# Two-layer cross-attention: the value products of a pair of batches in one burst

**Profiler page.** One profiled execution on the slowest core, in us unless ns is written; L12 is line 12 of the kernel. 1 busy time (PEld: TensorE's weight loads), 2 busy tenths in 40 slices (PEclk: granted clock), 3 DMA queues, 4 the chain that ended last, 5 costly groups with the idle time before them and its releaser, 6 DMA issues.

```text
span 253.0 us, 7469 instructions
## 1 busy us (share of the span) xinstructions
PE 225.8 (89%) x2424; PEld 172.2 (68%) x2424; DVE 160.1 (63%) x1261; ACT 157.7 (62%) x355; POOL 179.9 (71%) x230
## 2 busy tenths in 40 slices
PE   7888888999999999999999999998989898988741
PEld 7555576787778878788787778865656565755520
DVE  3456687676567865567675557767685757576620
ACT  3445667667678677676747667665656564746632
POOL 3599988879699796878857586867575757576601
PEclk9999999999999999999999999999999999999995
DMA  6404700000000000000000000010101010000000
GB/s 191 174 3 132 248 18 5 22 0 25 3 5 19 0 25 0 19 8 0 25 0 23 3 14 13 1 45 0 41 4 44 1 43 3 23 22 23 0 21 21
DMA packets 7525, 8.01 MB, mean 32 GB/s; under 512 B 1600, under 2 KB 6848, under 8 KB 7488
## 3 DMA queue, kind: packets, MB, share of 16 engines
q1 hardware_dynamic: 7200, 7.28, 8.8%
q10 hardware_dynamic: 288, 0.27, 0.4%
HBM read 4.53 MB, written 1.05 MB: 22 GB/s over the span
## 4 chain that ended last, share of the span: by engine, by line
PE 63%; DVE 19%; POOL 10%; issue 4%; ACT 2%; DMA 1%; POOLq 0%; DVEq 0%; ACTq 0%
PE S L205 12%; PE O L220 12%; PE E L234 10%; DVE t_sb L564 7%; POOL t_sb L668 6%; PE S L234 5%; DVE t_sb L562 5%; PE D L337 4%; PE D L329 3%; PE O L245 2%; PE D L289 2%; PE D L290 2%; DVE o_n L575 2%; PE D L320 2%; PE D L359 2%
## 5 line engine op out<-in xcount | busy, mean ns | idle before, releaser
L668 POOL TENSOR_TENSOR t_sb<-t_sb,mx 128x512 f32<-128x512 f32 x128 | 131.8, 1042 | 34.7 <-DVE t_sb L564 24.6
L431 ACT ACTIVATE p_sb<-E 128x512 f32<-128x512 f32 x96 | 57.3, 597 | 60.7 <-PE E L234 60.0
L564 DVE TENSOR_SCALAR_CACHE_REDUCE t_sb<-S 128x128 f32<-128x128 f32 x256 | 57.2, 286 | 28.2 <-PE S L205 28.2
L562 DVE CUSTOM_DVE_ANT_0 t_sb<-S,mb 128x128 f32<-128x128 f32 x256 | 57.1, 286 | 26.5 <-PE S L205 26.5
L234 PE MATMUL E<-ident,t_sb 128*128 128x128 f32 x384 | 60.6, 280 | 7.3 <-ACT p_sb L431 5.6
L234 PEld LDWEIGHTS E<-ident,t_sb 128*128 128x128 f32 x384 | 41.0, 141 | 37.5 <-issue 30.5
L205 PE MATMUL S<-kbd,q_sb 32*128 32x512 f32 x256 | 36.5, 640 | 0.0
L220 PE MATMUL O<-p_sb,v_aug 128*32 128x128 f32 x1024 | 34.6, 276 | 0.0
L220 PEld LDWEIGHTS O<-p_sb,v_aug 128*32 128x32 f32 x1024 | 26.0, 109 | 4.8 <-issue 2.7
L562 DVE DVE_READ_ACCUMULATOR2_ANT mx<- 128x1 f32 x256 | 21.3, 83 | 0.0
L564 DVE DVE_READ_ACCUMULATOR t_sb<-S 128x1 f32 x256 | 21.3, 83 | 0.0
(11 more groups left out here) (83 smaller groups left out, 330.9 us busy)
## 6 DMA issues: line engine op xcount, KB each, us to landing
kbd<-k_sb SPq DMA_DIRECT2D x60, 32.0 KB, 1.8
x_all<-in_x SPq DMA_DIRECT2D x8, 128.0 KB, 4.1
m_all<-in_mask SPq DMA_DIRECT2D x8, 128.0 KB, 4.2
cT<-in_ctxT SPq DMA_DIRECT2D x2, 512.0 KB, 5.6
out_dram<-y_out SPq DMA_DIRECT2D x8, 128.0 KB, 2.0
wT<-in_w SPq DMA_DIRECT2D x1, 640.0 KB, 5.6
rep<-in_rows ACTq DMA_DIRECT2D x1, 256.0 KB, 4.3
wT<-in_w SPq DMA_DIRECT2D x1, 256.0 KB, 3.0
```

The costliest lines, as they stand in the source:

```text
L431: A(p_sb[:, u % RP], turn_bank(r)[:], ACT.Exp).then_inc(s_exp, 1)
L562: last = V.tensor_tensor_reduce(t, s, mb[:, n % 2], 1.0, -3.4e38, ALU.add, ALU.max, top)
L564: last = V.tensor_scalar(t, s, 1.0, None, ALU.mult, ALU.max, accum_out=top)
L668: G_.tensor_tensor(t, t, mx[:, u % RT].unsqueeze(2).to_broadcast([128, UH, S]), ALU.subtract).then_inc(s_sub, 1)
```

**Timings so far.**

- time, median of 3 runs: 255.86 us (255.03 to 256.88)
- profiled execution: its time / its span: 254.95 us / 253.0 us
- TensorE busy (matmul): 225.8 us, 89%
- TensorE weight load busy: 172.2 us, 68%
- GpSimd busy: 179.9 us, 71%
- VectorE busy: 160.1 us, 63%
- ScalarE busy: 157.7 us, 62%
- chain that ended last: PE 63%, DVE 19%, POOL 10%, issue 4%, ACT 2%, DMA 1%
- matmul busy in 120 to 135 us (first layer): 15.00 of 15 us
- matmul busy in 210 to 240 us (second layer): 25.35 of 30 us

**Computes.**

```python
# layer 0, for tgt = x, memory = ctx, mask
t = layer_norm(tgt, g1, be1)
q, k, v = (heads(t @ W.T + b) for W, b in ((Wq, bq), (Wk, bk), (Wv, bv)))
p = softmax(q @ k.T / sqrt(8) + (1 - mask) * -1e9)
tgt = tgt + merge(p @ v) @ Wo.T + bo
tgt = tgt + (memory @ Wg.T + bg)
tgt = tgt + relu(layer_norm(tgt, g2, be2) @ W1.T + b1) @ W2.T + b2
# layer 1, query from layer 0, keys and values from ctx
p = softmax(heads(tgt @ Wq.T + bq) @ heads(ctx @ Wk.T + bk).T / sqrt(8))
y = layer_norm(merge(p @ heads(ctx @ Wv.T + bv)) @ Wo.T + bo + tgt, gamma, beta)
```

**Modification.** The values of both units of a group are computed together, at the end of the even step; one bank then holds 4 x 128 columns. Copy, turn, normalisation, turn back and output are done once per group, in the odd step, on twice the width. The buffers oT, rden and o_n double.

```diff
-        oT = sb("oT", [128, NT * VW])
-        rden = sb("rden", [128, NH])
-        o_n = sb("o_n", [128, NH, HD])
+        oT = sb("oT", [128, 2 * NT * VW])
+        rden = sb("rden", [128, 2 * NH])
+        o_n = sb("o_n", [128, 2, NH, HD])
 # TensorE
-            def values(n):
-                G, b = divmod(n, 2)
-                pe.wait_ge(s_exp, UN * (n + 1))
-                if b == 0:
-                    pe.wait_ge(s_vaug, G + 1)
-                if n > 0:
-                    pe.wait_ge(s_aT, n)
-                for xx in range(2):
...
+            def values(G):
+                pe.wait_ge(s_exp, UN * (2 * G + 2))
+                pe.wait_ge(s_vaug, G + 1)
+                if G > 0:
+                    pe.wait_ge(s_aT, G)
+                for b in range(2):
+                    for xx in range(2):
...
+                                last = mm(O_ps[VW * j:VW * (j + 1), half(2 * b + xx)], pair[:, VW * y:VW * (y + 1)],
+                                          p_sb[:, (UN * (2 * G + b) + r) % RP, half(i)], start=(y == 0), stop=(y == 1))
-            def o_turn(n):
-                for c in range(2):
+            def o_turn(G):
+                for c in range(4):
-            def o_back(n):
-                transpose(O_ps[:, half(0)], o_n[:, :, :].rearrange("p h d -> p (h d)"), ident[:]).then_inc(s_oback, 1)
+            def o_back(G):
+                for b in range(2):
+                    last = transpose(O_ps[:, half(b)], o_n[:, b].rearrange("p h d -> p (h d)"), ident[:])
+                last.then_inc(s_oback, 1)
-                if any_batch(n - 2):
-                    o_turn(n - 2)
+                if odd and any_group(m - 1):
+                    o_turn(m - 1)
-                if any_batch(n - 2):
-                    o_back(n - 2)
+                if odd and any_group(m - 1):
+                    o_back(m - 1)
                 else:
...
                         turn_xn2(m - 2)
-                if any_batch(n - 1):
-                    values(n - 1)
+                    if any_group(m - 1):
+                        values(m - 1)
 # ScalarE, in the same places of the odd step only
-                A(oT[:], O_ps[:, 0:NT * VW], ACT.Copy).then_inc(s_oT, 1)
+                A(oT[:], O_ps[:], ACT.Copy).then_inc(s_oT, 1)
-                A(aT[:, G % 2, b], O_ps[:, half(0)], ACT.Identity, bias=col(BV if first_layer(G) else BV1)).then_inc(s_aT, 1)
+                A(aT[:, G % 2].rearrange("p b t -> p (b t)"), O_ps[:, 0:TG], ACT.Identity,
+                  bias=col(BV if first_layer(G) else BV1)).then_inc(s_aT, 1)
 # VectorE, in the odd step only
-                nv = O_ps[:, 0:NT * VW]...
+                nv = O_ps[:]...
                 V.reciprocal(rv, nv[:, :, :, HD]).then_inc(s_rden, 1)
-                                rv.unsqueeze(3).to_broadcast([128, NT, 2, HD]), ALU.mult).then_inc(s_on, 1)
+                                rv.unsqueeze(3).to_broadcast([128, 2 * NT, 2, HD]), ALU.mult).then_inc(s_on, 1)
```

More of the change, by code:

```diff
@@ L206, in scores @@
                        start=True, stop=True).then_inc(s_S, 1)
-            def values(n):
-                G, b = divmod(n, 2)
-                pe.wait_ge(s_exp, UN * (n + 1))
-                if b == 0:
-                    pe.wait_ge(s_vaug, G + 1)
-                if n > 0:
-                    pe.wait_ge(s_aT, n)
-                for xx in range(2):
[L216 to L221, removed]
+            def values(G):
[5 more added lines that the diff above has]
+                    for xx in range(2):
+                        for y in range(2):
+                            for j in range(4):
+                                r, i = divmod(8 * xx + 2 * j + y, UH)
+                                pair = v_aug[:, G % RV, b, 4 * xx + j].rearrange("p y e -> p (y e)")
+                                last = mm(O_ps[VW * j:VW * (j + 1), half(2 * b + xx)], pair[:, VW * y:VW * (y + 1)],
+                                          p_sb[:, (UN * (2 * G + b) + r) % RP, half(i)], start=(y == 0), stop=(y == 1))
                 last.then_inc(s_V, 1)
@@ L235, in turn @@
                 last.then_inc(s_turn, 1)
-            def o_turn(n):
-                pe.wait_ge(s_oT, n + 1)
-                for c in range(2):
+            def o_turn(G):
+                pe.wait_ge(s_oT, G + 1)
+                for c in range(4):
                     last = transpose(O_ps[:, half(c)], oT[:, half(c)], ident[:])
                 last.then_inc(s_oturn, 1)
-            def o_back(n):
-                pe.wait_ge(s_on, n + 1)
-                transpose(O_ps[:, half(0)], o_n[:, :, :].rearrange("p h d -> p (h d)"), ident[:]).then_inc(s_oback, 1)
+            def o_back(G):
+                pe.wait_ge(s_on, G + 1)
+                for b in range(2):
+                    last = transpose(O_ps[:, half(b)], o_n[:, b].rearrange("p h d -> p (h d)"), ident[:])
+                last.then_inc(s_oback, 1)
             def turn_xn(G):
@@ L352, in attn_out @@
                     pe.wait_ge(s_c[1], 16)
-                pe.wait_ge(s_aT, 2 * G + 2)
+                pe.wait_ge(s_aT, G + 1)
                 for b in range(2):
@@ L429, in exps, with o_out, a_out @@
                 if u >= RP:
-                    act.wait_ge(s_V, (u - RP) // UN + 1)
+                    act.wait_ge(s_V, (u - RP) // (2 * UN) + 1)
                 A(p_sb[:, u % RP], turn_bank(r)[:], ACT.Exp).then_inc(s_exp, 1)
-            def o_out(n):
-                act.wait_ge(s_V, n + 1)
-                A(oT[:], O_ps[:, 0:NT * VW], ACT.Copy).then_inc(s_oT, 1)
-            def a_out(n):
-                G, b = divmod(n, 2)
-                act.wait_ge(s_oback, n + 1)
+            def o_out(G):
+                act.wait_ge(s_V, G + 1)
+                A(oT[:], O_ps[:], ACT.Copy).then_inc(s_oT, 1)
+            def a_out(G):
+                act.wait_ge(s_oback, G + 1)
                 if G >= 2:
                     act.wait_ge(s_OP, G - 1)
-                A(aT[:, G % 2, b], O_ps[:, half(0)], ACT.Identity, bias=col(BV if first_layer(G) else BV1)).then_inc(s_aT, 1)
+                A(aT[:, G % 2].rearrange("p b t -> p (b t)"), O_ps[:, 0:TG], ACT.Identity,
+                  bias=col(BV if first_layer(G) else BV1)).then_inc(s_aT, 1)
             def norm_a(g):
@@ L500, in v_out @@
                     else:
-                        act.wait_ge(s_V, 2 * (G - RV) + 2)
+                        act.wait_ge(s_V, G - RV + 1)
                     A(v_aug[:, G % RV, :, :, :, 0:HD].rearrange("p b t y d -> p (b t y) d"),
@@ L515, in _ @@
                 m, odd = divmod(n, 2)
-                if any_batch(n - 2):
-                    o_out(n - 2)
+                if odd and any_group(m - 1):
+                    o_out(m - 1)
                 if any_batch(n - 1):
@@ L529, in _ @@
                     norm_b(m - 2)
-                if any_batch(n - 2):
-                    a_out(n - 2)
+                if odd and any_group(m - 1):
+                    a_out(m - 1)
                 if any_batch(n):
@@ L565, in scores_max, with normalise @@
                 last.then_inc(s_max, 1)
[L567 to L571, removed]
+            def normalise(G):
+                dve.wait_ge(s_oturn, G + 1)
+                if G > 0:
+                    dve.wait_ge(s_oback, G)
+                nv = O_ps[:].rearrange("p (t w) -> p t w", w=VW)[:, :, 0:2 * OW].rearrange("p t (y e) -> p t y e", e=OW)
                 rv = rden[:].rearrange("p (t y) -> p t y", y=2)
                 V.reciprocal(rv, nv[:, :, :, HD]).then_inc(s_rden, 1)
-                dve.wait_ge(s_rden, n + 1)
-                V.tensor_tensor(o_n[:, :, :].rearrange("p (t y) d -> p t y d", y=2), nv[:, :, :, 0:HD],
-                                rv.unsqueeze(3).to_broadcast([128, NT, 2, HD]), ALU.mult).then_inc(s_on, 1)
+                dve.wait_ge(s_rden, G + 1)
+                V.tensor_tensor(o_n[:].rearrange("p b (t y) d -> p (b t) y d", y=2), nv[:, :, :, 0:HD],
+                                rv.unsqueeze(3).to_broadcast([128, 2 * NT, 2, HD]), ALU.mult).then_inc(s_on, 1)
             def norm_stats(of, stats, mv, g, s_st, s_mv):
@@ L645, in _ @@
                     norm_shift(mv_a, rstd_a, nmr_a, m + 2, s_rsta, s_nmra)
-                if any_batch(n - 2):
-                    normalise(n - 2)
+                if odd and any_group(m - 1):
+                    normalise(m - 1)
                 if any_batch(n):
```

**Forecast.** TensorE bounds the first layer; in the second, the even step's second turn waits for the second subtraction. 255.9 + 3 (first layer) + 4 (second), less about 1 for switches, gives 262 us, 8 times in 10 between 256.5 and 266.

**After the run.** New time over old: 1.0329, so slower.

The changed kernel takes 264.06 us (263.52 to 265.72) against 255.89 us for the kernel before in the same rounds: a ratio of 1.0329, 95% interval 1.027 to 1.0388. It is slower by 8.2 us. The profiled execution has a span of 261.1 us against 253.0, so the two traces hold the whole difference (8.1 us).

A forecast was written before the change was run, and what follows sets the result against it.

The forecast's parts named there:

- who follows whom: First layer, TensorE: moving a 1.01 us values burst to the even step gains nothing itself; only the order of work matters.
- Second layer: Even step grows by 1.0 us, odd step gives back only 0.5: net +0.5 us per group, 4 us in eight.
- First layer: Even step: the inverse root ends later after the scores start, stalling TensorE's second turn 0.4 us per group, about 3 in eight.
- the terms said: First layer, even step: root 2.44 us after scores start, shift 0.3, second maximum 0.9, second subtraction 1.04; turn at about 4.8.
- The end was counted like any other group: Second layer: net +0.5 us per group, 4 us in eight, with no separate term for the kernel's end.
- fewer switches between small and full arrays: Whole kernel: switches between small and full arrays become fewer, taking about 1 us off the sum.
- The way to the other side: A burst of 64 costs say 1.6 us, giving back 0.4 in 16 groups; first layer's stall hidden; near 253 us.
- The rival: Once per group: the wider copy, turns and normalisation cost the time; splitting the burst again leaves 262 us or more.

**Why the prediction was right in its direction and where its steps missed.**

The main cause of the 8.2 us is where the change puts the burst of values of a group's first unit on TensorE: out of the odd step, behind the waits of the next even step. With this half of the burst alone put back at the end of the odd step, output still once per group, the kernel took 259.48 us. With spare work added at the end to hold the clock up, that kernel took 256.97 us and the changed kernel 263.27, so the place of the half burst is worth 6.3 us. With that half left in the even step but moved into a wait, it took 254.93 us, where the changed kernel takes 264.06 us and the kernel before 255.89 (256.89 in the rounds of that run).

- **262 us in 256.5 to 266, slower by over 1% with chance 0.76.** 264.06 us was measured, ratio 1.0329 (1.027 to 1.0388). Direction and range held. The sum came near partly by luck: a term that was too large and one that was too small offset each other.
- **The change removes no TensorE work; what counts is who follows whom.** Right: matmul busy time is 225.8 us before and 224.3 us after. ScalarE and VectorE lose 2.1 and 3.1 us of work, which gives nothing back.
- **Second layer: the even step grows by 1.0 us, the odd one gives back 0.5.** Right within 0.03 us in steady steps: 7.04 to 8.01 and 6.36 to 5.86 us. The even step's turns wait for other engines, and the burst stands behind those waits. The scores after the odd step meet the exponential, which before ended 0.77 us ahead of them (184.75 us in the chain of waits; the timeline has the scores at 184.68). From step 16 to 30 the loss is 3.5 us, half a microsecond in each of seven groups.
- **First layer: the inverse root for the second norm, on GpSimd, now delays the even step's second turn, 0.4 us of stall per group, about 3 us in eight.** The mechanism and the size in one group are right: the second turn began 4.89 us after the scores (the terms said add up to 4.7, the text said 4.8), and TensorE would have wanted it at 4.44 (4.3 was said). With GpSimd's power operation left out, a cut of 0.71 us in that chain, the even step fell from 8.44 to 7.99 us, TensorE was fully busy, and steps 0 to 16 became 2.8 us shorter, while no step of the kernel before moved. The step that missed is the sum over eight groups: steps 0 to 16, with seven of them, lost 1.68 us, not 2.8. The prediction took a pair of steps as 14.94 us, from one stretch late in the first layer. In the four pairs of steps from 6 to 14 the kernel before had 15.31 us on average, partly from a wait for GpSimd in the odd step (TensorE was busy 7.89 of 7.99 us in step 9). The changed kernel removed that and had 15.40: the odd step fell by 1.02 us, more than its burst less the moved turns, 0.68. The stall was offset there by a wait that went away.
- **The end was counted like any other group, at half a microsecond each for its last two.** This is the larger miss: 2.67 us of the 8.1 us lie behind the start of step 30, where that gives 1.0. Two bursts there are 0.88 and 0.87 us longer with nothing to hide them, the links of the final chain (copy, turn, normalise, turn back, output) are longer by 0.9 us together, and the last projection took 1.21 instead of 0.70 us at the lower clock. Only 0.6 us come back, between the start of step 31 and the last burst, where a burst of 32 is gone.
- **About 1 us less for fewer switches between small and full arrays.** The burst of 64 costs 1.89 us, not 2.02, 0.13 us per group or 2 us in sixteen: the right sign, and twice the size that was said. No run separates the switch from other causes.
- **The way to the other side, a burst of 64 in 1.6 us and a hidden stall.** The burst did not come near 1.6 us, and the stall was not hidden. The loss went away only when the first half of the burst was moved into a wait (254.93 us); that is no faster than the kernel before at the same clock, 254.9 to 256.0 us.

The rival, that the wider chain per group costs the time, falls for the main part. With the burst split again and the clock kept up it leaves 0.42% (ratio 1.0042, 1.0015 to 1.007), about 1 us. That compares a kernel with the clock held up to one without; between the two profiled executions it is 1.7 us (254.7 against 253.0), of which 0.8 lie behind step 30, and 0.07 us in a steady pair of steps of the second layer. The kernel before with its clock held up was not run.

The Trainium skill's page Perfetto Trace Analysis, section Optimization Strategy, says that a kernel can have several regimes with different most-contended engines, and to look for gaps within one regime. The trace agrees in part: TensorE is the busiest engine in both layers, but it has no gap in step 14 (7.26 of 7.26 us busy) and gaps in step 24 (5.89 of 7.04). The prediction split the kernel into two regimes, the layers; the filling and the end behave differently again.

**What to carry to other kernels.**

On an engine that runs in program order, moving work between two steps is free only where both steps are bound by that engine. Where a step waits for others, ask whether the moved work lands in front of those waits (it may be hidden) or behind them (it is paid in full), and which wait stops the step it leaves. Joining two narrow operations into one wide one saves busy time but lengthens the latency at the end of the pipeline; count fill and end as regimes of their own, and read the period of every group before multiplying one by their number.

**What the runs showed of the hardware.**

- TensorE's granted clock can fall from 1.00 to 0.50 (2.4 to 1.2 GHz) amid work with only short idle times. In the kernel with half of each burst put back in the odd step it fell from 242 us on, after idle times of 0.78 and 1.45 us ahead of two short groups of matmuls; a burst of 32 then took 1.91 us instead of 1.01. 29 spare turns in such waits kept it at 1.00 up to 250.7 us and gave back 2.5 us of 259.5. The Trainium skill's page TensorE: Matmul & The Clock Gate, Part 1, says that the throttled state is the default and that activity releases it. These profiles agree: 0.50 after the short groups, 1.00 with the spare turns.
- It is not the same in each execution. The kernel before ran at a mean clock of 0.985 to 0.989 in some executions and 0.972 to 0.976 in others, and took 254.9 to 256.0 or 256.6 to 257.1 us. With the spare turns behind the last scores, the changed kernel's profile shows 0.63 and 0.52 at 234 to 238 us, ahead of where they stand, and the burst of 64 at 2.78 us; in the profile without them the clock was 1.00 there.
- 64 recorded matmuls of 32 output rows in one burst (32 calls in the kernel) cost 1.89 us, a burst of 32 costs 1.01: nearly linear.
- Twice the width costs well under twice the time: ScalarE's copy from 256 to 512 columns went from 384 to 597 ns, VectorE's product from 128 to 256 columns from 291 to 424 ns. GpSimd's power operation on 128x2 values took 709 ns, its subtraction on 128x512 took 1042.
